# Edges sorted by source in two halves, the third layer summed in two passes, lane one-hots of the first layer on ScalarE

**Profile.** One profiled execution on the slowest core, in us unless ns is written; L12 is line 12 of the kernel. 1 busy time (PEld: TensorE's weight loads), 2 busy tenths in 40 slices (PEclk: granted clock), 3 DMA queues, 4 the chain that ended last, 5 costly groups with the idle time before them and its releaser, 6 DMA issues.

```text
span 4008.9 us, 58805 instructions
## 1 busy us (share of the span) xinstructions
PE 2788.4 (70%) x10712; PEld 1818.0 (45%) x10713; DVE 2278.9 (57%) x5184; ACT 1024.6 (26%) x2278; POOL 2178.7 (54%) x2085
## 2 busy tenths in 40 slices
PE   3568878857777777777696666666647677667762
PEld 1134555635555555553333555444424444444441
DVE  6996686557776666655432222223216666665566
ACT  1000111136555545544300000000013333333320
POOL 0550061047777766664303777777757777666520
PEclk6577888879899999988698767787768888888885
DMA  3000000045555555540043333333336666555520
GB/s 73 0 0 0 0 1 0 0 148 185 184 183 174 169 161 161 161 136 0 21 132 116 108 108 109 108 109 109 107 118 161 159 148 151 143 132 135 128 72 26
DMA packets 215730, 414.64 MB, mean 103 GB/s; under 512 B 40103, under 2 KB 134449, under 8 KB 213110
## 3 DMA queue, kind: packets, MB, share of 16 engines
q0 software_dynamic: 90000, 248.44, 22.9%
q1 hardware_dynamic: 101550, 116.96, 9.5%
q10 hardware_dynamic: 24060, 48.11, 3.6%
HBM read 384.16 MB, written 29.21 MB: 103 GB/s over the span
## 4 chain that ended last, share of the span: by engine, by line
PE 32%; POOL 19%; issue 17%; DVE 14%; DVEq 9%; ACT 5%; DMA 2%; ACTq 1%; POOLq 0%; SPq 0%
POOL stage L581 17%; PE psum L1047 6%; PE psum L1240 6%; PE psum L1120 4%; PE psum L988 3%; PE psum L977 3%; PE psum L948 3%; POOL stage L613 3%; DVE stage L1516 2%; PE psum L1226 2%; DVE stage L1514 2%; ACT hT L692 2%; ACT hT L691 2%; DVEq L1514 1%; DVE hT L1637 1%
## 5 line engine op out<-in xcount | busy, mean ns | idle before, releaser
L581 POOL DMA_INDIRECT stage<-h_table,src_idx x625 | 687.8, 1100 | 296.5 <-issue 175.2
L581 POOL DMA_INDIRECT stage<-xt_table,rel_idx x625 | 591.2, 946 | 410.7 <-DMA xt_table<-hT 220.6
L613 POOL DMA_INDIRECT stage<-hh_table,src_idx x625 | 610.8, 977 | 295.8 <-issue 178.5
L1139 PE MATMUL psum<-stage,onehot 128*125 x1440 | 497.4, 513 | 273.1 <-SPq L490 204.0
L1047 PE MATMUL psum<-hT 128*128 128x313 f16 x2500 | 420.1, 330 | 209.8 <-ACT hT L692 209.8
L1139 PEld LDWEIGHTS psum<-stage,onehot 128*125 128x125 f32 x1440 | 358.0, 258 | 404.2 <-issue 331.4
L1791 DVE SCALAR_TENSOR_TENSOR onehot<-src_f,bounds,psum 128x375 f32<-128x375 f32 (+1 forms) x288 | 153.9, 540 | 539.6 <-PE psum L1139 526.8
L1514 DVE TENSOR_SCALAR stage<-hT,block_base,moves 128x500 f16 x776 | 361.0, 465 | 154.7 <-PE psum L977 80.1
L1047 PEld LDWEIGHTS psum<-hT 128*128 128x128 f16 x2500 | 259.1, 107 | 372.5 <-ACT hT L692 249.9
L977 PE MATMUL psum<-stage 128*125 x776 | 303.1, 505 | 170.1 <-DVE stage L1516 150.0
L691 ACT ACTIVATE hT<-hT,moves 128x128 f16<-128x128 f16 x625 | 243.0, 389 | 447.5 <-DVE hT L1637 447.5
(11 more groups left out here) (329 smaller groups left out, 4037.7 us busy)
## 6 DMA issues: line engine op xcount, KB each, us to landing
stage<-in_edge_attr SPq DMA_DIRECT2D x125, 640.0 KB
hT<-dst_table ACTq DMA_DIRECT2D x132, 312.5 KB
xt_table<-hT SPq DMA_DIRECT2D x20, 896.0 KB
stage<-h_table,src_idx POOLq DMA_INDIRECT x625
stage<-xt_table,rel_idx POOLq DMA_INDIRECT x625, 2.7
stage<-hh_table,src_idx POOLq DMA_INDIRECT x625
nodes_b<-start_table ACTq DMA_DIRECT2D x130, 20.0 KB
hh_table<-hh_out ACTq DMA_DIRECT2D x20, 115.5 KB
```

The costliest lines, as they stand in the source:

```text
L581: pool.indirect_dma_start(into[:, b, j, 0:D], None, table, bass.IndirectOffsetOnAxis(ap=idx[:, g, j:j + 1], axis=0)).then_inc(s_rows[b], 16)
L613: pool.indirect_dma_start(rows_att[:, at, j, :], None, hh_table, bass.IndirectOffsetOnAxis(ap=src_idx[:, g, j:j + 1], axis=0)).then_inc(s_ ...
L1139: made = [nc.tensor.matmul(out_[:, 0:D], onehot[0][:, j, 0:WN], rows_att[:, at, j, 0:D].rearrange("p r d -> p (r d)"), start=False, stop=F ...
```

**Timings so far.**

| what | us |
|---|---|
| time, median of 3 runs | 4000.39 |
| the profiled execution, its own time | 4010.61 |
| its span | 4008.9 |
| PE busy | 2788.4 (70%) |
| DVE busy | 2278.9 (57%) |
| POOL busy | 2178.7 (54%) |
| ACT busy | 1024.6 (26%) |

**Task.**

```python
src = randint(0, 2500)                      # 80000 edges
dst = sort(2500 * uniform ** 2)             # sorted, src follows it
...
h = relu(layernorm(x))                      # first layer: mean of h[src] over each dst
x = x + (segment_sum(h[src], dst) / max(counts, 1)) @ W_l.T + h @ W_r.T + b_r
h = relu(layernorm(x))                      # second layer: sum of relu(h[src] + edge_attr)
agg = segment_sum(relu(h[src] + edge_attr), dst)
... (two products with a norm over all nodes behind each)
h = relu(layernorm(x))                      # third layer
xt = einsum('ni,rio->rno', h, weight)       # 8 relations
x = x + relu(segment_sum(xt[edge_type, dst], src) + bias)
h = relu(layernorm(x))                      # fourth layer: attention over the edges of each dst
```

**Patch.** The edges are put in order of source within each of two halves (65 and 60 groups, in the given order of `dst`), so that the permutation's one-hots and products are half as wide. The third layer goes over the 20 windows twice: the first pass sums the first half into `acc`, the second adds the other half to it. The first half needs only the table's windows up to its highest `dst` (`needed`, computed from the data, in pairs of windows); gathers begin when those are stored, and the products of the other windows are made between the windows of the first pass. The table is filled with zeros during the first layer, its stores go by ScalarE's queue, its products use two banks instead of four, and its weights lie in other places. In the first layer the lane one-hots go from VectorE (one `is_equal` for each tile) to ScalarE (an absolute value for each tile, then one ReLU for the pair). The clearing of `acc` before the fourth layer goes from one GpSimd memset to 20 ScalarE copies.

```diff
     BN, KEEP = 25, 4
+    HG = NG // RING // 2 * RING + RING
+    HALVES = ((0, HG), (HG, NG))
...
-        w_rel = stage[:, RING * GT * (DH + D) - KD * R * D:RING * GT * (DH + D)].rearrange("p (k r d) -> p k r d", k=KD, r=R)
+        w_rel = [t.rearrange("p (r d) -> p r d", r=R) for t in (w12[:], stage[:, 2 * CHUNK * GT * DH - R * D:])]
...
+        def end_of(eng, p, w):
+
+            return eng.value_load(ends[0:1, p, bass.ds(w, 1)], min_val=HALVES[p][0] + 1, max_val=HALVES[p][1])
+
+        def pairs_needed(eng):
+
+            eng.wait_ge(s_lists, 2)
+            return eng.value_load(needed[0:1, 0:1], min_val=3, max_val=NW // 2)
+
+        def pairs_with_products(eng, with_products, without):
+
+            ahead = eng.value_load(needed[0:1, 1:2], min_val=2, max_val=NW // 2 - 1)
+            end = eng.value_load(needed[0:1, 2:3], min_val=1, max_val=NW // 2 - 2)
+            with eng.If(end > 1):
+                with eng.Fori(1, end) as i:
+                    with_products(i, nc.s_assert_within(eng.snap(i + ahead), 3, NW // 2 - 1, skip_runtime_bounds_check_because="the loop ends there"))
+            with eng.Fori(end, NW // 2 - 1) as i:
+                without(i)
...
+            for w in range(NW):
+                sp.dma_start(xt_table.rearrange("(w p r) d -> w p r d", r=R, p=WN)[w, :, :, :],
+                             zeros[0:WN, 0:D].rearrange("p (r d) -> p r d", r=1).broadcast_to([WN, R, D])).then_inc(s_wrel, 16)
             sp.wait_ge(s_h[1], NW)
...
+            need = pairs_needed(sp)
+            for b in range(2):
+                sp.wait_ge(s_xt[b], 32 * need)
+            sp.sem_inc(s_go, 1)
...
-            pool.wait_ge(s_nb, NB_BASE[1] + NW)
-            nc.gpsimd.memset(acc[:], 0.0).then_inc(s_zero[3], 1)
             pool.wait_ge(s_src_lane, 1)
...
-            gathers(2, rel_idx, rows_att[:, 0:LONG, :, :], xt_table, [(s_xt[b], 32 * NW // 2) for b in range(2)])
+            gathers(2, rel_idx, rows_att[:, 0:LONG, :, :], xt_table, [(s_go, 1)],
+                    {HG: [(s_xt[b], 32 * NW // 2) for b in range(2)]})
...
+            made = Visits(act, GT * NBLK // NW)
+
+            def lanes_of_block(block):
+
+                first, end = tiles_of_block(act, block)
+                with act.Fori(first, end, 2) as t:
+                    v = made.next()
+                    r = bass.ds(place_in_ring(act, v), 1)
+                    minus = minus_lane[:, bass.ds(t, 2)]
+                    act.wait_ge(s_used, v)
+                    for k in range(2):
+                        nc.scalar.activation(hot_lane[:, r, k, 0:WN].rearrange("p r k -> p (r k)"), tile_iota[:, 0:WN], ACT.Abs,
+                                             bias=minus[:, k:k + 1])
+                    act.drain()
+                    both = hot_lane[:, r, :, 0:WN].rearrange("p r t k -> p (r t) k")
+                    nc.scalar.activation(both, both, ACT.Relu, bias=ones[:, 0:1], scale=-1.0).then_inc(s_hot_lane, 1)
+
...
             def counts_of_window(w, b, first):
 
-                if not first:
-                    act.wait_ge(s_agg, w - 1)
                 for k in range(PER_WINDOW):
-                    keep_counts(w, b, k)
-                    if k == 0 and not first:
-                        keep_turned(w - 2, b)
+                    lanes_of_block(PER_WINDOW * w + k)
+                    if k > 0:
+                        if k == 1 and not first:
+                            act.wait_ge(s_agg, w - 1)
+                        keep_counts(w, b, k - 1)
+                        if k == 1 and not first:
+                            keep_turned(w - 2, b)
+                    elif not (first and b == 0):
+                        keep_counts(w - 1, 1 - b, PER_WINDOW - 1)
 
...
-            turned(2, KD)
+
+            xt_h = xt_table.rearrange("(w p r) d -> w p (r d)", r=R, p=WN)
+
+            def store_xt(w, b):
+
+                act.wait_ge(s_ev, EV_BASE[2] + R // 2 * (w + 1))
+                moved_in_two(act, xt_h[bass.ds(w, 1), :, :].rearrange("w p c -> (w p) c"), xt_out[:, b, :], s_xt[b])
+
+            def table_pair(i, first):
+
+                for b in range(2):
+                    w = 2 * i + b
+                    act.wait_ge(s_nt, NT_BASE[2] + w + 1)
+                    if not first:
+                        act.wait_ge(s_mm, MM_BASE[2] + MM_STEPS[2] * (w - 1))
+                    nc.scalar.activation(nodesT_b[:, b, 0:KD * WN], bank[b][:, 0:KD * WN], ACT.Copy).then_inc(s_ntc, 1)
+                for b in range(2):
+                    store_xt(2 * i + b, b)
+            act.wait_ge(s_wrel, 16 * (KD + NW))
+            table_pair(0, True)
+            with act.Fori(1, NW // 2) as i:
+                table_pair(i, False)
...
+                nc.scalar.activation(acc[:, bass.ds(v, 1), 0:D].rearrange("p w d -> p (w d)"), zeros[0:WN, 0:D], ACT.Copy
+                                     ).then_inc(s_zero[3], 1)
...
-                    each_window(pe, RING * i + b, first_visit, visit, by=int(l == 2))
-                    after(i, b)
-                rings(pe, step)
+                    each_window(pe, RING * i + b, first_visit, visit)
+                for p, (lo, hi) in enumerate(HALVES):
+                    def step_and_after(i, b):
+                        step(i, b)
+                        after(i, b, p)
+                    rings(pe, step_and_after, lo // RING, hi // RING)
...
+                    pe.wait_ge(s_hot_lane, v)
                     for k in range(2):
                         last = nc.tensor.matmul(out_[:, 0:KEYS], hot_lane[:, r, k, 0:WN].rearrange("p r k -> p (r k)"),
                                                 hot_key[:, r, k, :].rearrange("p r k -> p (r k)"), start=False, stop=False)
...
 
-            HALF = (NG * GT + 1) // 2
-
-            def permute(j_stat, j_mov, start, stop):
+            def permute(p, j_stat, j_mov, start, stop):
+                n = GT * (HALVES[p][1] - HALVES[p][0])
                 for k in range(2):
-                    for part in range(2):
-                        n = min(HALF, NG * GT - HALF * part)
-                        last = nc.tensor.matmul(bank[2 * k + part][:, 0:n], j_stat(k), j_mov(HALF * part, n), start=start, stop=stop)
+                    last = nc.tensor.matmul(bank[2 * k + p][:, 0:n], j_stat(k), j_mov[:, 0:n], start=start, stop=stop)
...
+            permute(1, lambda k: ident[:], zeros, True, False).then_inc(s_turned, 1)
+
+            def permute_group(i, b, p):
 
                 pe.wait_ge(s_turn, RING * i + b + 1)
                 for j in range(GT):
-                    last = permute(lambda k: turn_p[b % 2][:, j, k, :], lambda o, n: turn_t[b % 2][:, j, o:o + n], False, False)
+                    last = permute(p, lambda k: turn_p[b % 2][:, j, k, :], turn_t[b % 2][:, j, :], False, False)
...
             def products2(i, b, first):
 
...
                 for q in range(R // 2):
-                    if not (first and b == 0):
-
-                        pe.wait_ge(s_ev, EV_BASE[2] + R // 2 * (2 * i + b - 1) + q + 1)
+                    if not (first and b == 0 and q < 2):
+
+                        pe.wait_ge(s_ev, EV_BASE[2] + R // 2 * (2 * i + b) + q - 1)
                     for k in range(KD):
-                        last = nc.tensor.matmul(bank[2 + q][0:WN, :], nodesT_b[:, b, WN * k:WN * k + WN],
-                                                w_rel[:, k, 2 * q:2 * q + 2, :].rearrange("p r d -> p (r d)"),
+                        last = nc.tensor.matmul(bank[2 + q % 2][0:WN, :], nodesT_b[:, b, WN * k:WN * k + WN],
+                                                w_rel[k][:, 2 * q:2 * q + 2, :].rearrange("p r d -> p (r d)"),
                                                 start=(k == 0), stop=(k == KD - 1))
                     last.then_inc(s_mm, 1)
-            pe.wait_ge(s_wrel, 16 * KD)
-            two_steps(turn(2, KD), products2)
...
+            pe.wait_ge(s_wrel, 16 * (KD + NW))
+            need = pairs_needed(pe)
+            two_steps(turn(2, KD), products2, need)
...
 
-            def sum_window(i, b, first):
+            def open_sum(b):
+                out_ = bank[6 + b][0:WN, :]
+                nc.tensor.matmul(out_[:, 0:D], no_16[:, 0:WN], no_16[:, 0:D], start=True, stop=False)
+                return out_
+
+            def close_sum(b):
+                nc.tensor.matmul(bank[6 + b][0:WN, 0:1], no_16[:, 0:WN], no_16[:, 0:1], start=False, stop=True).then_inc(s_window, 1)
+
+            def sum_first_half(i, b, first, table=None):
 
                 w = 2 * i + b
+                end = end_of(pe, 0, w)
                 out_ = bank[6 + b][0:WN, :]
-                end = end_of(pe, w)
-                if not first:
-                    pe.wait_ge(s_evict, w - 1)
-                nc.tensor.matmul(out_[:, 0:D], no_16[:, 0:WN], no_16[:, 0:D], start=True, stop=False)
-                start = 0
+                if first and b == 0:
+                    open_sum(b)
+                    start = 0
+                else:
```

(198 more changed lines are left out.)

31 lines of the change are left out of this document (16 added, 15 removed).

**Predicted.** Bounds: VectorE and TensorE alternating, with ScalarE becoming co-limit, in the first layer; GpSimd's gathers and ring waits in the second; gathers in the third. Sum: 4000 - 10 - 70 - 90 = 3830 us, range 3745 to 3910.

**Outcome.**

| | median, us | runs |
|---|---|---|
| before | 4000.37 | 8 (3994.27 to 4006.16) |
| after | 3758.87 | 8 (3752.71 to 3769.14) |

A forecast was written before the change was run, and what follows sets the result against it.

The forecast's parts named there:

- all three places of the gain: First, second and third layers, forecast to give 10, 70 and 90 us.
- ScalarE would become the co-limit: First layer: 388 pairs at 1.35 us take ScalarE about 525 us, beside its 69 us; only 10 us back.
- ring waits of 94 us mostly vanish: Second layer: halved permutation matmuls and one-hots remove most of GpSimd's 94 us waiting for TensorE, gaining 70 us.
- the gathers' own time stays: Second layer: GpSimd's 687 us of gathering is unchanged, so the gain comes from its ring waits.
- 110 us from the early start: Third layer: three pairs of windows, 51 us, and a store, 8, suffice before gathers begin, instead of waiting 169 us.
- 20 us given back: Third layer: remaining products, about 8 us a window, barely fit between sums; second-pass windows are shorter; 20 us lost.
- The way to a slower kernel: First layer: drain and ring wait make ScalarE's pair 2.2 us, layer some 935 us, kernel near 4100 us; slower 0.05.

**Why the prediction was right, and which of its terms were too small.**

The forecast was 3830 us, in a range of 3745 to 3910; 3758.87 us was measured. The direction and all three places of the gain were right; the gain was forecast at 170 us and measured at 241. The main cause of the outcome is the earlier start of the third layer's gathers, worth about half of it: with the whole table made before the first gather the kernel took 3881.22 us, 118 us more than the changed kernel by the ratios. The half-wide ordering of the edges is worth 85 us (undone, 3846.83 us) and the lane one-hots on ScalarE 52 us (undone, 3817.17 us). The three sum to 255 us. By the traces the change's small additions ahead of the second layer cost some 9 us of that, which no run shows by itself; the rest is within the intervals.

- **First layer: ScalarE would become the co-limit, so only 10 us come back.** This step failed. ScalarE's cost was nearly right: by the timeline a pair of tiles took it 1.40 us (forecast 1.35). The count was wrong: the forecast set all 388 pairs against a stretch of 665 us, but by the trace before only 663 of the 776 counting matmuls, some 332 pairs, run in it. These at 1.35 us, with ScalarE's 69 us of copies, come to 517 of 665 us before any loop starts, which is no limit. After the change ScalarE ran 328 pairs in the stage's 625 us and still waited 90 us for TensorE, while TensorE waited for its lanes 24.5 us. TensorE's waits for VectorE fell from 150.0 to 83.7 us. 66 less there and 24.5 more for ScalarE make a net gain of about 42, and the stage ended 39.5 us earlier. What counted was who made TensorE wait last.
- **Second layer: ring waits of 94 us mostly vanish, 70 us; the gathers' own time stays.** The first half held: the ring waits went from 93.6 to 34.7 us (59 less, of 70 forecast), and with the wide one-hots and products put back they were 85.7 us. The second half failed: GpSimd's gather instructions of this layer went from 687.8 to 661.8 us; 25 of these 26 us had been lost beside the 625-wide one-hots (27.3 us by the trace before, 2.5 after). With only VectorE's one-hots wide again, they took 698.7 us and the kernel 3801.32 us, 40 us more by the ratios. The mis-sized term is this one: the forecast counted VectorE's narrower one-hots as VectorE's time, not as time in which GpSimd is held up.
- **Third layer: 110 us from the early start.** This held. The gathers could begin 58 us after the table began (forecast 59), against 169 us before, and the stretch from the second layer's last gather to the third's first fell by 115.4 us.
- **Third layer: 20 us given back, because the remaining products barely fit between the sums and the second pass has shorter windows.** This failed. First to last the 625 gathers took 780.4 us before, 780.3 us after, and 780.5 us with the products made ahead; GpSimd waited 1.2 us for the ring in all. The gathers alone pace this stage, TensorE had the room (busy 578 us of 780, 513 before), and the ring of eight took up what the windows with products lagged.
- **The way to a slower kernel**, a ScalarE pair of 2.2 us, did not come about.

The stretch behind the third layer's gathers was 12 us shorter in the trace after, but in the four kernels with a part undone, whose code there is the same, it lay between 1055 and 1078 us. So this difference is not put down to the change.

**What to carry to other kernels.**

Where a stage is paced by a queue of gathers, look for what keeps the first of them waiting: ordering the data so that an early part of a table is enough for the first half moved 118 us here, and the work taken out of the way ran beside the gathers for nothing. An engine that takes over work is to be judged by who waits for it last, not by its summed time beside the stage's length; and where that sum is used, both must be counted over the same stretch. When VectorE's work beside GpSimd's gathers shrinks, count the gathers' own durations too.

**What was not expected of the hardware.**

VectorE's operations lengthen GpSimd's gather instructions, and which ones do so shows in the trace. The 625 gathers of the second layer are sorted by what VectorE ran beside them. Each cell gives their number and by how much they together took longer than 0.945 us each, worked out from the starts and lengths in the traces:

| the gather | before | after | VectorE's one-hots wide again |
|---|---|---|---|
| began under the add of two SBUF operands, 128x1280 f32 (or up to 0.1 us before it) | 106, 69.6 us | 117, 68.3 us | 112, 79.1 us |
| else had an order one-hot beside it, 16 bit, 625 wide (after: 325 or 300) | 308, 27.3 us | 314, 2.5 us | 319, 28.7 us |
| neither | 211, 0.3 us | 194, 0.4 us | 194, 0.4 us |

Halving the one-hot's width did not halve its effect but nearly removed it, and this is almost the whole difference between before and after. The adds, which the change does not touch, cost about as much before as after; in the last column they cost 11 us more than after, because more of the gathers happened to begin in an add's first half. How an add does it shows in the times (start, length). These lines are from the timelines of GpSimd and VectorE in the changed kernel, put in order:

```profile
1605.07 0.95 POOL L613 DMA_INDIRECT stage<-h_table,src_idx  x1 [0.30 <-issue]
1605.21 1.48 DVE L1772 TENSOR_TENSOR stage<-stage 128x1280 f32<-128x1280 f32 x1
1606.32 1.20 POOL L613 DMA_INDIRECT stage<-h_table,src_idx  x1 [0.30 <-issue]
```

The first gather began 0.14 us before the add and took its usual 0.95 us. The second began under it and ended 0.83 us after it. So it is throughout: in the three traces all 299 gathers that began more than 0.1 us into an add ended 0.81 to 0.83 us after the add's end, and the 94 that began more than 0.1 us before an add, with no one-hot beside them, took 0.001 us over on average (within 0.1 us of an add's start both occur). The add holds up a gather that is about to start, and not one that is under way. For the one-hots the effect is also shown by the kernel that widened them alone; no kernel was run without the add.

The Trainium skill, in "SBUF — State Buffer", section "SBUF: two separate sides", says that VectorE and GpSimd take turns on a shared pair of SBUF ports, held for a whole instruction, and that GpSimd cannot write descriptors while VectorE runs a two-port mode. The table agrees with a hold-up of that kind beside the 625-wide one-hots (27.3 us for 308 gathers), and shows next to none beside the narrow ones (2.5 us for 314); in which mode either runs, no run here shows. The same page's section "Who interferes with whom" infers that a `tensor_tensor` does not stall descriptor generation. The times above agree with that as far as a gather under way is generating descriptors, since the add did not lengthen it (0.001 us over); the gather that waits for the add's end is one that has not begun.
